# Queries and keys copied head by head from SBUF to SBUF, in place of a way through DRAM

## The chip, the cores and the metric

The kernel runs on the 8 cores of one Trainium2 chip. Each core takes two of the four 128-row tiles of one of the four sequences. The metric is the device time in microseconds (us) of the slowest core.

## The reference

A transformer layer on x of shape (4, 512, 1024), float32. Biases are small random numbers, and weights of the feed-forward part are whole numbers from -127 to 127 held as int32.

```python
# attention: 32 heads of 32
q, k, v = split(layernorm(x) @ w_qkv.T + b_qkv)
scores = q @ k.T / sqrt(32) + slopes[h] * (key_position - 511)
attn = softmax(where(query_position >= key_position, scores, -1e9))
x = x + layernorm((attn @ v) @ w_out.T + b_out)
# feed-forward, 2752 wide
y = layernorm(x)
h = silu(y @ w_gate.T * s_gate) * (y @ w_up.T * s_up)
x = x + layernorm(h @ w_down.T * s_down)
```

## The kernel before, in words

A core holds one sequence (512 tokens) and owns two of its query tiles, 256 rows. All products are made in float32r with each operand split into a high part and the rest (low), three passes (`PASSES`) high x high, high x low, low x high, summed in PSUM. So a projection of 128 outputs over 1024 inputs is 24 matmuls of 8 chunks each pass.

The 32 heads are 8 groups of `HPG` = 4. A group's queries (s = 0, 256 columns) and keys (s = 1, 512 columns) are an *item*, numbered 2g + s. An item goes this way:

- SyncE (SP) loads its 512 KB of weights into one of three buffers (`load_wqk`, L263 to L266), when the item three before it is projected.
- GpSimd (POOL) splits the weights (`split_wqk`, L1163 to L1168: `w_hi`, then `w_lo`).
- TensorE (PE) projects it in 24 matmuls (`queries_keys`, L426 to L447), with the outputs of the four heads on partitions 0-31, 32-63, 64-95 and 96-127.
- ScalarE (ACT) adds the bias and writes `qk_f` (`queries_keys_out`, L703 to L711).
- GpSimd splits `qk_f` into `qk_parts`, high (L1177) then low (L1179), in `split_qk`. There is one `qk_parts` tile for queries and one for keys, so an item's split waits until the tile's last content has left.
- SyncE (`stack`, L274 to L295) brings the parts into the stacked tiles `q_stack` and `k_stack`, double-buffered by group.

The stacked tiles are what lets one matmul do a head's three passes. Partitions 0-31, 32-63 and 64-95 hold three pieces of one head (queries: high, low, high; keys: high, high, low), partitions 96-97 two rows for the ALiBi term, and the free dimensions are head and token. Contracting 98 partitions (L538) gives the scores with the position term. The heads, which lie on partitions after the projection, have to move to the free dimension, and only a DMA moves data between partitions here. Before the change SyncE wrote each part of an item to a DRAM buffer `qk_dram` (L282, L284), waited until it had landed, and loaded it back in the order (d, head, token) in three DMAs of 32 partitions (L294), one for each piece.

SyncE issues all DMAs of the kernel in the order of its program: first the inputs, weights of the values' first half (`load_wv`) and three items' weights, then for items 0, 1 and 2: load the weights three items ahead, `stack(item)`. The first two quarters of the values' second half (`wv_raw`) are issued ahead of item 2. Then a loop over the heads m = 0 to 31. At each odd m it does `stack` for item (m + 7) // 2 - 1 (item 3 at m = 1, item 12 at m = 19, item 15 at m = 25), followed by the weights three items ahead (the last, item 15's, after item 12's stack at m = 19). At m = 1 two more `wv_raw` loads follow. From m = 16 on one 512 KB piece of the output weights (`wo_raw`, L337) is issued at each m.

TensorE's heads loop (L528 to L571) has a step for each head m: scores of head m (2 matmuls, L538), half of the fill work, transposes of the probabilities of head m - 1 (L546), the other half of the fill, and probabilities x values of head m - 2 (L567). The fill is the projection of later items (L445, 12 matmuls a step up to m = 24), the second half of the values (L421, 8 matmuls a step from m = 4 to m = 15), and later the output projection (L491). At the first head of a group TensorE waits until both stacked tiles of the group are full (L534, L535). VectorE (DVE) subtracts the mask and takes the row maximum (L989), ScalarE takes the exponential (L747) and evacuates the transposes (L754), VectorE makes their low part (L1011).

GpSimd's own order in the same steps: two `wv_hi` splits at m = 0 and two at m = 2 (L1202, each waits for its `wv_raw` load), then at odd m `split_qk` of that step's item and `split_wqk` of the item two after it.

After the heads: output projection, norm and residual, transposes, and the feed-forward part of 22 tiles, whose weights SyncE loads after the attention.

Of the kernel before, what the change touches and what calls it, by code (L numbers as in the profile page):

```python
# [7 lines left out]
F32, F32R, I32 = mybir.dt.float32, mybir.dt.float32r, mybir.dt.int32  # L8
# [3 lines left out]
P = 128  # L12
BATCH, SEQ, DIM = 4, 512, 1024
HEADS, HD = 32, 32
# [38 lines left out]
SCALE = HD ** -0.5  # L53
EXACT = 1 << 12
EXACT_BITS = int(np.float32(EXACT).view(np.int32))
STACK = (16 * (PASSES + 1), 16 * PASSES)

FIRST_NORM = TT
SECOND_NORM = FIRST_NORM + SLOTS
# [21 lines left out]
def build(nc, x, mask_in, k_rows, q_rows, w_qk, w_v, b_qk, b_v, w_out, b_out,  # L81
          w_gu, w_gu_last, w_down, w_down_last, s_gu, s_gu_last, s_down, ident_in, out):
    q_rows_dram = nc.dram_tensor("q_rows_dram", [GROUPS, 2, HPG * QW], F32, kind="Internal").ap()
    qk_dram = [[nc.dram_tensor(f"qk_dram{s}_{b}", [P, 2, w], F32, kind="Internal").ap() for b in range(2)]
               for s, w in enumerate((QW, SEQ))]
    k_rows_dram = nc.dram_tensor("k_rows_dram", [2, HPG * SEQ], F32, kind="Internal").ap()
    ctx = ExitStack()
    with ctx:
# [13 lines left out]
        def sem(name):  # L102
            return ctx.enter_context(nc.semaphore(name))
# [107 lines left out]
        qk_done, qk_out = sem("qk_done"), sem("qk_out")  # L211
        qk_hi_ready = [sem(f"qk_hi_ready{s}") for s in range(2)]
        qk_lo_ready = [sem(f"qk_lo_ready{s}") for s in range(2)]
        hi_spilled = [[sem(f"hi_spilled{s}_{n}") for n in range(2)] for s in range(2)]
        lo_spilled = [[sem(f"lo_spilled{s}_{n}") for n in range(2)] for s in range(2)]
        stacked = [[sem(f"stacked{s}_{n}") for n in range(2)] for s in range(2)]
        scores_done, max_ready, exp_done = sem("scores_done"), sem("max_ready"), sem("exp_done")
        p_tr, pt_hi_ready, pt_lo_ready = sem("p_tr"), sem("pt_hi_ready"), sem("pt_lo_ready")
        av_done, av_lo_out, o_sum_out, o_added = sem("av_done"), sem("av_lo_out"), sem("o_sum_out"), sem("o_added")
# [24 lines left out]
        def wait(eng, s, value):  # L244

            if value > 0:
                eng.wait_ge(s, value)
# [14 lines left out]
        def _(sp):  # L262
# [11 lines left out]
            def stack(item):  # L274


                g, s = divmod(item, 2)
                b = g % 2

                wait(sp, stacked[s][b], STACK[s] * (g // 2))  # L280
                sp.wait_ge(qk_hi_ready[s], g + 1)
                sp.dma_start(qk_dram[s][b][:, 0, :], qk_parts[s][:, 0, :].bitcast(F32)).then_inc(hi_spilled[s][b], 16)  # L282
                sp.wait_ge(qk_lo_ready[s], g + 1)
                sp.dma_start(qk_dram[s][b][:, 1, :], qk_parts[s][:, 1, :].bitcast(F32)).then_inc(lo_spilled[s][b], 16)  # L284

                wait(sp, scores_done, SLOTS * HPG * (g - 1))
                if s == 0:
                    sp.dma_start(q_stack[b][3 * HD:3 * HD + 2, :, :].rearrange("p h t -> p (h t)").bitcast(F32),
                                 q_rows_dram[g]).then_inc(stacked[s][b], 16)
                dst = (q_stack, k_stack)[s][b]  # L290
                for part, pieces in enumerate(((((0, 2), (1,)), ((0, 1), (2,)))[s])):
                    sp.wait_ge((hi_spilled, lo_spilled)[part][s][b], 16 * (g // 2 + 1))
                    for piece in pieces:
                        sp.dma_start(dst[HD * piece:HD * piece + HD, :, :].bitcast(F32),  # L294
                                     qk_dram[s][b][:, part, :].rearrange("(h d) t -> d h t", d=HD)).then_inc(stacked[s][b], 16)  # L295

            for n in range(OH):
                sp.dma_start(x_in[0][:, n * N:(n + 1) * N], x[0:P, n * N:(n + 1) * N]).then_inc(x0_loaded[n], 16)
# [103 lines left out]
        def _(pe):  # L402
# [125 lines left out]
            for m in range(LAST):  # L528
                g, hh = divmod(m, HPG)
                for i in range(SLOTS):  # L530
                    if m < HEADS:
                        if hh == 0 and i == 0:

                            for s in range(2):  # L534
                                pe.wait_ge(stacked[s][g % 2], STACK[s] * (g // 2 + 1))  # L535

                        wait(pe, max_ready, SLOTS * (m - 1) + i + 1)
                        nc.tensor.matmul(s_bank[i][:, 0:WIDTH[i]], q_stack[g % 2][0:3 * HD + 2, hh, i * P:(i + 1) * P],  # L538
                                         k_stack[g % 2][0:3 * HD + 2, hh, 0:WIDTH[i]], start=True, stop=True).then_inc(scores_done, 1)
                fill(m, 0)  # L540
                for i in range(SLOTS):
                    if 0 <= m - 1 < HEADS:
                        pe.wait_ge(exp_done, SLOTS * (m - 1) + i + 1)
                        wait(pe, pt_lo_ready, SLOTS * (m - 2) + i + 1)
                        for j in range(WIDTH[i] // P):
                            tr = nc.tensor.transpose(tr_bank[i][:, j * P:(j + 1) * P],  # L546
                                                     probs[(m - 1) % 2][:, START[i] + j * P:START[i] + (j + 1) * P], ident[:])
                        tr.then_inc(p_tr, 1)
                fill(m, 1)
                if 0 <= m - 2 < HEADS:  # L550

                    n = m - 2
                    half, hv = divmod(n, VHEADS)
                    parts = slice(0, 3) if n % 2 == 0 else slice(2, 5)
                    pe.wait_ge(pt_lo_ready, SLOTS * (n + 1))
                    pe.wait_ge(v_lo_ready, TT * (half + 1))
                    if n == 0:
                        pe.wait_ge(zeros_ready, 4)

                    wait(pe, o_added, n)  # L560
                    wait(pe, o_sum_out, n)
                    for kb in range(TT):
                        for part, pt in enumerate((pt_hi, pt_lo)):

                            first = PT_START[0] + kb if kb * P < WIDTH[0] else 0
                            second = PT_START[1] + kb
                            mm = nc.tensor.matmul(av_bank[0:3 * HD, 0:QW].rearrange("p (t q) -> p t q", q=P),  # L567
                                                  v_st[half][:, kb, hv // 2, parts, :].rearrange("p a d -> p (a d)"),
                                                  pt[n % 2][:, first:second + 1:second - first, :],
                                                  start=(kb == 0 and part == 0), stop=(kb == TT - 1 and part == 1))  # L570
                    mm.then_inc(av_done, 1)  # L571
# [560 lines left out]
        def _(pool):  # L1132
# [37 lines left out]
            def split_qk(item):  # L1170
                g, s = divmod(item, 2)
                pool.wait_ge(qk_out, 2 * g + s + 1)

                if g:
                    pool.wait_ge(hi_spilled[s][(g - 1) % 2], 16 * ((g - 1) // 2 + 1))
                    pool.wait_ge(lo_spilled[s][(g - 1) % 2], 16 * ((g - 1) // 2 + 1))
                nc.gpsimd.tensor_scalar(qk_parts[s][:, 0, :], qk_f[s][:], 1.0, 1.0, ALU.mult, ALU.mult).then_inc(qk_hi_ready[s], 1)  # L1177
                pool.wait_ge(qk_hi_ready[s], g + 1)
                nc.gpsimd.tensor_tensor(qk_parts[s][:, 1, :], qk_f[s][:], qk_parts[s][:, 0, :].bitcast(F32), ALU.subtract).then_inc(qk_lo_ready[s], 1)  # L1179
# [126 lines left out]
```

## Time and profile before

| | us |
|---|---|
| median of 3 runs | 391.3 (387.41, 391.3, 391.63) |
| the profiled execution | 388.48 |
| its span, slowest core (core 0) | 386.7 |
| spans of cores 0 to 7 | 386.7, 386.4, 381.5, 384.5, 385.1, 381.6, 379.8, 383.5 |
| busy on core 0: TensorE matmul | 346.5 (90%) |
| VectorE, ScalarE, GpSimd | 257.9, 207.5, 129.0 |

The span is the time from a core's first to its last instruction; the execution's own time is 1.8 us more. In the rows below, PE is TensorE's matmuls, PEld its weight loads, SPq SyncE's issuing of DMAs. L538 is line 538 of the kernel. A figure in square brackets at the end of a row is the idle time of the engine just ahead of it and what ended it; "issue" means that the profile shows nothing that it waited for. The granted clock of TensorE is a share of 2.4 GHz.

### The profile page before, as it was taken

Reading aid. Unit: us, or ns where it says so; the run is one execution under the profiler, and the core shown is the slowest. Engines: PE = TensorE matmul, PEld = TensorE weight load, DVE = VectorE, ACT = ScalarE, POOL = GpSimd, SP = SyncE. Lnnn points to the kernel's source line nnn. Section 1 sums busy time; section 2 is a strip of 40 time slices with the busy share of each in tenths; the row PEclk is TensorE's granted clock in tenths of the full one; section 3 lists DMA queues with packets and bytes.
Section 4 is the critical chain, followed back from the end, with each engine's and each line's share of the span. In section 5 each row is a group of like instructions: output and inputs, shape, how many; then the busy total and the mean of one; then the engine's idle time right before and its main releaser. Section 6 shows DMA issues by size and latency. Waiting matters only on the chain.

```text
span 386.7 us, 6078 instructions; the slowest of 8 cores (379.8 to 386.7 us)
## 1 busy us (share of the span) xinstructions
PE 346.5 (90%) x2128; PEld 304.6 (79%) x2128; DVE 257.9 (67%) x473; ACT 207.5 (54%) x359; POOL 129.0 (33%) x111
## 2 busy tenths in 40 slices
PE   2599979699999999998599988979999999999991
PEld 1388868589888888987477767779999999999970
DVE  4595013657656666767358784999988668767654
ACT  1522115436554655867277953675866656755431
POOL 0729646066553244655644720230000000000002
PEclk9999998879999999999699999999999999999997
DMA  7940686757417266578859322599999979750003
GB/s 167 358 135 2 153 207 238 184 139 216 149 55 165 96 188 181 137 204 246 220 158 281 121 78 86 162 298 335 340 346 340 371 264 317 254 187 2 0 1 114
DMA packets 25276, 72.43 MB, mean 187 GB/s; under 512 B 3429, under 2 KB 8693, under 8 KB 22550
## 3 DMA queue, kind: packets, MB, share of 16 engines
q1 hardware_dynamic: 25242, 71.99, 60.2%
q8 instruction: 19, 0.31, 0.4%
q14 instruction: 15, 0.12, 0.1%
HBM read 64.64 MB, written 7.42 MB: 186 GB/s over the span
## 4 chain that ended last, share of the span: by engine, by line
PE 70%; DMA 9%; DVE 7%; issue 6%; ACT 3%; POOL 2%; SPq 1%; POOLq 0%; DVEq 0%; ACTq 0%
PE bank L636 21%; PE bank L445 13%; PE bank L660 10%; PE bank L421 9%; PE bank L567 5%; PE bank L546 4%; DMA qk_dram<-qk_parts 3%; DMA w_raw<-in_w_qk 3%; PE bank L491 2%; PE bank L538 2%; DMA wv_raw<-in_w_v 2%; DVE bn L873 2%; DMA k_stack<-qk_dram 2%; ACT pt_hi L754 1%; DVE probs L989 1%
## 5 line engine op out<-in xcount | busy, mean ns | idle before, releaser
L1011 DVE TENSOR_TENSOR pt_lo<-bank,pt_hi 128x256 fp32r<-128x256 f32 x64 | 35.6, 558 | 39.0 <-ACT pt_hi L754 37.7
L1139 POOL TENSOR_TENSOR rstd<-var_eps,neg_half 128x1 f32<-128x1 f32 x10 | 5.9, 589 | 153.5 <-DVE var_eps L876 153.4
L955 DVE TENSOR_REDUCE w_max<-gu_raw 128x1 f32<-128x1024 int32 (+1 forms) x44 | 52.0, 1185 | 0.0
L747 ACT ACTIVATE probs<-probs,neg_max 128x256 f32<-128x256 f32 x64 | 37.8, 613 | 24.9 <-DVE neg_max L989 23.1
L989 DVE CUSTOM_DVE_ANT_0 probs<-bank,mask 128x256 f32<-128x256 f32 x64 | 33.1, 552 | 23.0 <-PE bank L538 21.7
L636 PE MATMUL bank<-yt_hi,gu_hi 128*128 128x256 f32 x336 | 47.1, 283 | 0.7 <-ACT yt_hi L784 0.7
L636 PE MATMUL bank<-yt_lo,gu_hi 128*128 128x256 f32 x336 | 47.2, 283 | 0.0
L636 PEld LDWEIGHTS bank<-yt_hi,gu_hi 128*128 128x128 f32 x336 | 44.4, 191 | 2.3 <-ACT yt_hi L784 0.9
L772 ACT ACTIVATE gu_hi<-gu_raw 128x1024 fp32r<-128x1024 int32 (+1 forms) x44 | 44.9, 1030 | 0.4 <-DMA gu_raw<-in_w_gu 0.4
L636 PEld LDWEIGHTS bank<-yt_lo,gu_hi 128*128 128x128 f32 x336 | 43.3, 192 | 0.0
L1168 POOL TENSOR_TENSOR w_lo<-w_raw,w_hi 128x1024 fp32r<-128x1024 f32 x16 | 38.5, 2406 | 1.3
L660 PE MATMUL bank<-wd_hi,h_hi 128*128 128x512 f32 x88 | 34.0, 392 | 0.7 <-DVE h_hi L1073 0.7
L567 PE MATMUL bank<-pt_hi,v_st 128*96 128x256 f32 x128 | 31.9, 282 | 3.1 <-DVE o_t L1004 3.0
L754 ACT ACTIVATE pt_hi<-bank 128x256 fp32r<-128x256 f32 x64 | 29.0, 485 | 9.8 <-PE bank L546 9.0
L660 PE MATMUL bank<-wd_hi,h_lo 128*128 128x512 f32 x84 | 33.0, 393 | 0.0
L567 PE MATMUL bank<-pt_lo,v_st 128*96 128x256 f32 x128 | 31.5, 280 | 0.0
L735 ACT ACTIVATE av_lo<-bank 32x256 f32<-32x256 f32 x32 | 12.0, 376 | 33.6 <-PE bank L567 33.2
L445 PE MATMUL bank<-xt_hi,w_lo 128*128 128x512 f32 (+1 forms) x128 | 29.7, 360 | 0.0
L445 PE MATMUL bank<-xt_lo,w_hi 128*128 128x512 f32 (+1 forms) x128 | 29.6, 359 | 0.0
L445 PE MATMUL bank<-xt_hi,w_hi 128*128 128x512 f32 (+1 forms) x128 | 28.0, 346 | 1.3 <-POOL w_hi L1166 1.3
L546 PE MATMUL bank<-ident,probs 128*128 128x128 f32 x192 | 27.5, 278 | 0.8 <-DVE pt_lo L1011 0.7
L796 ACT ACTIVATE silu_g<-bank,scale_gu 128x256 f32<-128x256 f32 (+1 forms) x22 | 10.4, 472 | 32.7 <-PE bank L636 32.1
(101 smaller groups left out, 697.9 us busy)
## 6 DMA issues: line engine op xcount, KB each, us to landing
gu_raw<-in_w_gu SPq DMA_DIRECT2D x21, 1024.0 KB, 10.4
wd_raw<-in_w_down SPq DMA_DIRECT2D x21, 512.0 KB, 11.8
w_raw<-in_w_qk SPq DMA_DIRECT2D x16, 512.0 KB, 6.9
k_stack<-qk_dram SPq DMA_DIRECT2D x24, 256.0 KB, 5.7
wv_raw<-in_w_v SPq DMA_DIRECT2D x8, 512.0 KB, 8.9
qk_dram<-qk_parts SPq DMA_DIRECT2D x16, 256.0 KB, 2.3
wo_raw<-in_w_out SPq DMA_DIRECT2D x8, 512.0 KB, 8.0
q_stack<-qk_dram SPq DMA_DIRECT2D x24, 128.0 KB
```

The costliest lines, as they stand in the source:

```text
L421: mm = nc.tensor.matmul(dst[:], xs[:, c, t * P:(t + 1) * P], ws[:, c, :], start=(r == 0), stop=(r == VP - 1))
L445: mm = nc.tensor.matmul(dst, ws[:, c, :], src, start=(r == 0), stop=(r == PASSES * KC - 1))
L546: tr = nc.tensor.transpose(tr_bank[i][:, j * P:(j + 1) * P], probs[(m - 1) % 2][:, START[i] + j * P:START[i] + (j + 1) * P], ident[:])
L567: mm = nc.tensor.matmul(av_bank[0:3 * HD, 0:QW].rearrange("p (t q) -> p t q", q=P), v_st[half][:, kb, hv // 2, parts, :].rearrange("p a d ...
L636: mm = nc.tensor.matmul(dst, ws[:, w, c, :], ys[:, c, :], start=(k == 0 and c == 0), stop=(k == len(passes) - 1 and c == KC - 1))
L660: mm = nc.tensor.matmul(o_bank[t][n][:], hs[0:count, t * P:(t + 1) * P], ws[0:count, n * N:(n + 1) * N], start=(j == 0 and k == 0), stop=( ...
L747: nc.scalar.activation(pr, pr, ACT.Exp, bias=neg_max[:, m % 2, i:i + 1], scale=-1.0).then_inc(exp_done, 1)
L772: nc.scalar.activation(gu_hi[j % GU_RING][at], gu_raw[n][at], ACT.Copy).then_inc(gu_hi_ready, 1)
L955: nc.vector.tensor_reduce(top, src, AX.XY if w < 2 else AX.X, ALU.max, apply_absolute_value=True).then_inc(seen, 1)
L989: nc.vector.tensor_tensor_reduce(out=probs[m % 2][:, at], in0=s_bank[i][:, 0:WIDTH[i]], in1=mask[:, at], scale=1.0, scalar=3e38, op0=ALU.a ...
L1011: nc.vector.tensor_tensor(pt_lo[n % 2][at], tr_bank[i][:, 0:WIDTH[i]].rearrange("p (j q) -> p j q", q=P), pt_hi[n % 2][at].bitcast(F32), A ...
L1168: nc.gpsimd.tensor_tensor(w_lo[n][:], w_raw[n][:], w_hi[n][:].bitcast(F32), ALU.subtract).then_inc(w_lo_ready[n], 1)
```

## The change

The DRAM buffers `qk_dram` and the spills into them go. `stack` copies from `qk_parts` to the stacked tile directly, with one DMA for each head and piece: 8 for the high part (two pieces of queries 0 and 2, or keys 0 and 1, by four heads), 4 for the low part. A copy has 32 partitions and 256 (queries) or 512 (keys) float32 in each, 32 or 64 KB. Each head of each stacked tile has a semaphore of its own, so TensorE waits at each head for that head's three query and three key copies only; the position rows of the queries (`rows_q`) are waited for once a group. SyncE's wait for older scores, which protects the stacked tile, now stands ahead of everything in `stack`; GpSimd's wait ahead of overwriting `qk_parts` is for the copies to have landed, in place of the spills.

```diff
-STACK = (16 * (PASSES + 1), 16 * PASSES)
+STACK = 16 * PASSES
...
-    qk_dram = [[nc.dram_tensor(f"qk_dram{s}_{b}", [P, 2, w], F32, kind="Internal").ap() for b in range(2)]
-               for s, w in enumerate((QW, SEQ))]
...
-        hi_spilled = [[sem(f"hi_spilled{s}_{n}") for n in range(2)] for s in range(2)]
-        lo_spilled = [[sem(f"lo_spilled{s}_{n}") for n in range(2)] for s in range(2)]
-        stacked = [[sem(f"stacked{s}_{n}") for n in range(2)] for s in range(2)]
+        rows_q = [sem(f"rows_q{n}") for n in range(2)]
+        stacked = [[[sem(f"stacked{s}_{n}_{h}") for h in range(HPG)] for n in range(2)] for s in range(2)]
...
-                wait(sp, stacked[s][b], STACK[s] * (g // 2))
-                sp.wait_ge(qk_hi_ready[s], g + 1)
-                sp.dma_start(qk_dram[s][b][:, 0, :], qk_parts[s][:, 0, :].bitcast(F32)).then_inc(hi_spilled[s][b], 16)
-                sp.wait_ge(qk_lo_ready[s], g + 1)
-                sp.dma_start(qk_dram[s][b][:, 1, :], qk_parts[s][:, 1, :].bitcast(F32)).then_inc(lo_spilled[s][b], 16)
-
                 wait(sp, scores_done, SLOTS * HPG * (g - 1))
                 if s == 0:
                     sp.dma_start(q_stack[b][3 * HD:3 * HD + 2, :, :].rearrange("p h t -> p (h t)").bitcast(F32),
-                                 q_rows_dram[g]).then_inc(stacked[s][b], 16)
+                                 q_rows_dram[g]).then_inc(rows_q[b], 16)
                 dst = (q_stack, k_stack)[s][b]
                 for part, pieces in enumerate(((((0, 2), (1,)), ((0, 1), (2,)))[s])):
-                    sp.wait_ge((hi_spilled, lo_spilled)[part][s][b], 16 * (g // 2 + 1))
-                    for piece in pieces:
-                        sp.dma_start(dst[HD * piece:HD * piece + HD, :, :].bitcast(F32),
-                                     qk_dram[s][b][:, part, :].rearrange("(h d) t -> d h t", d=HD)).then_inc(stacked[s][b], 16)
+                    sp.wait_ge((qk_hi_ready, qk_lo_ready)[part][s], g + 1)
+                    for h in range(HPG):
+                        for piece in pieces:
+                            sp.dma_start(dst[HD * piece:HD * piece + HD, h, :].bitcast(F32),
+                                         qk_parts[s][HD * h:HD * h + HD, part, :].bitcast(F32)).then_inc(stacked[s][b][h], 16)
...
-                        if hh == 0 and i == 0:
-
+                        if i == 0:
+                            if hh == 0:
+                                pe.wait_ge(rows_q[g % 2], 16 * (g // 2 + 1))
                             for s in range(2):
-                                pe.wait_ge(stacked[s][g % 2], STACK[s] * (g // 2 + 1))
+                                pe.wait_ge(stacked[s][g % 2][hh], STACK * (g // 2 + 1))
...
                 if g:
-                    pool.wait_ge(hi_spilled[s][(g - 1) % 2], 16 * ((g - 1) // 2 + 1))
-                    pool.wait_ge(lo_spilled[s][(g - 1) % 2], 16 * ((g - 1) // 2 + 1))
+                    for h in range(HPG):
+                        pool.wait_ge(stacked[s][(g - 1) % 2][h], STACK * ((g - 1) // 2 + 1))
```

## Rows read from the trace of the kernel before

**Rows 1.** The page's chain of waits that ended last, by line.

```profile
PE bank L636 21%; PE bank L445 13%; PE bank L660 10%; PE bank L421 9%; PE bank L567 5%; PE bank L546 4%; DMA qk_dram<-qk_parts 3%; DMA w_raw<-in_w_qk 3%; PE bank L491 2%; PE bank L538 2%; DMA wv_raw<-in_w_v 2%; DVE bn L873 2%; DMA k_stack<-qk_dram 2%; ACT pt_hi L754 1%; DVE probs L989 1%
```

**Rows 2.** Timeline, core 0, TensorE: start, duration, line, idle time before.

```profile
57.21 0.67 PE L538 MATMUL bank<-k_stack,q_stack 98*128 98x256 f32 x2 [2.07 <-DMA k_stack<-qk_dram]
...
76.51 0.98 PE L538 MATMUL bank<-k_stack,q_stack 98*128 98x256 f32 x2 [3.83 <-issue]
...
83.57 1.09 PE L421 MATMUL bank<-wv_hi,xt_hi 128*128 128x512 f32 x4
...
166.28 0.59 PE L538 MATMUL bank<-k_stack,q_stack 98*128 98x256 f32 x2 [0.27 <-issue]
179.91 1.62 PE L445 MATMUL bank<-xt_hi,w_hi 128*128 128x512 f32 x6 [1.31 <-POOL w_hi L1166]
189.27 0.98 PE L538 MATMUL bank<-k_stack,q_stack 98*128 98x256 f32 x2 [4.76 <-issue]
```

**Rows 3.** Timeline, core 0, SyncE's DMA issues.

```profile
47.04 0.34 SPq L282 DMA_DIRECT2D qk_dram<-qk_parts  x1
...
69.68 0.91 SPq L272 DMA_DIRECT2D wv_raw<-in_w_v  x2
...
111.48 0.34 SPq L282 DMA_DIRECT2D qk_dram<-qk_parts  x1
...
115.35 0.43 SPq L266 DMA_DIRECT2D w_raw<-in_w_qk  x1
...
163.21 0.33 SPq L282 DMA_DIRECT2D qk_dram<-qk_parts  x1
...
173.04 0.43 SPq L266 DMA_DIRECT2D w_raw<-in_w_qk  x1
```

**Rows 4.** Stretches, core 0: length, busy PE PEld DVE ACT POOL, clock, DMA share, GB/s.

```profile
58.00:62.00 4.00, 4.00 (x13) 3.09 (x13) 0.65 (x4) 1.23 (x2) 1.41 (x2) 0.63 0.89 332
76.00:82.00 6.00, 5.49 (x17) 4.38 (x18) 1.54 (x5) 1.29 (x3) 3.73 (x5) 0.54 0.56 213
84.00:156.00 72.00, 72.00 (x450) 63.62 (x448) 48.23 (x110) 40.41 (x86) 33.31 (x28) 1.00 0.53 146
188.00:194.00 6.00, 4.73 (x15) 3.98 (x16) 1.86 (x6) 1.61 (x3) 1.81 (x1) 0.50 0.72 223
```

**Rows 5.** The spill's tile view, core 0: ns to issue, min/median/max.

```profile
L282 SPq DMA_DIRECT2D qk_dram<-qk_parts x16: 326/338/782, 39.7 to 198.8; - x16
```

**Rows 6.** The page's DMA issues: count, KB each, us to landing.

```profile
k_stack<-qk_dram SPq DMA_DIRECT2D x24, 256.0 KB, 5.7
...
qk_dram<-qk_parts SPq DMA_DIRECT2D x16, 256.0 KB, 2.3
...
w_max_row<-w_max_p SPq DMA_DIRECT2D x1, 0.5 KB, 2.0
```

**Rows 7.** Timeline, core 0, GpSimd around items 3 and 13.

```profile
60.38 1.05 POOL L1202 TENSOR_SCALAR wv_hi<-wv_raw 128x1024 fp32r<-128x1024 f32 x1 [5.91 <-DMA wv_raw<-in_w_v]
...
63.64 1.29 POOL L1179 TENSOR_TENSOR qk_parts<-qk_f,qk_parts 128x512 fp32r<-128x512 f32 x1
...
77.76 1.04 POOL L1202 TENSOR_SCALAR wv_hi<-wv_raw 128x1024 fp32r<-128x1024 f32 x1 [9.33 <-DMA wv_raw<-in_w_v]
...
172.86 0.62 POOL L1177 TENSOR_SCALAR qk_parts<-qk_f 128x512 fp32r<-128x512 f32 x1 [1.32 <-ACT qk_f L710]
```

**Rows 8.** Timeline, core 4, TensorE's first scores of groups 0, 1 and 6.

```profile
57.47 0.59 PE L538 MATMUL bank<-k_stack,q_stack 98*128 98x256 f32 x2 [1.92 <-DMA k_stack<-qk_dram]
...
75.33 0.59 PE L538 MATMUL bank<-k_stack,q_stack 98*128 98x256 f32 x2 [3.73 <-issue]
...
187.54 0.98 PE L538 MATMUL bank<-k_stack,q_stack 98*128 98x256 f32 x2 [3.25 <-issue]
```

**Rows 9.** Stretches, core 4, columns as in rows 4.

```profile
76.00:80.00 4.00, 4.00 (x14) 3.14 (x13) 1.19 (x5) 1.24 (x2) 3.09 (x4) 0.57 0.53 210
186.00:194.00 8.00, 6.46 (x23) 5.37 (x24) 3.33 (x9) 3.16 (x5) 3.04 (x3) 0.59 0.78 245
```

## The prediction

> **What bounds the kernel now.** First the chain of waits by line [rows 1]: the matmuls lead it. Two DMA steps that the change touches stand in it, the copy of the split queries and keys to DRAM (3% of the span) and the key load back into the stacked tile (2%). The reader is to see that such steps are on the path at all, since a transfer hidden behind matmuls would not be there.
>
> Then the places: TensorE's timeline of the slowest core [rows 2]. Before the first scores of a group of four heads it stood idle at groups 0, 1 and 6: 2.07, 3.83 and 4.76 us. One more idle time, 1.31 us, waited for the split of the last projection weights.
>
> Third, what SyncE did then [rows 3]. The spill of item 12 (queries of group 6) was issued at 163.21. SyncE waits for it to land before it issues the loads back, and comes to the next weight load only at 173.04. That spill lay behind three 512 KB weight loads in the same DMA engines. The keys of group 6 are then one round trip late, and so are the weights behind the 1.31 us.
>
> Fourth, the stretches by window [rows 4]. From 84 to 156 us TensorE is busy 72 of 72 us: there the path is matmuls, and nothing on SyncE or the DMA engines can be won. After each of the three idle times the granted clock is 0.50 (1.2 GHz, the lower of its two levels) for some microseconds. What that costs is the busy time in the stretch times one minus the granted clock. Core 0: 4.00 x 0.37 + 5.49 x 0.46 + 4.73 x 0.50 = 1.5 + 2.5 + 2.4 = 6.4 us.
>
> So 11.97 us of idle time and 6.4 us of low clock, 18.4 us, hang on the stacked tiles on core 0.
>
> **The change part by part.**
>
> *Bytes and counts.* Before, an item (a group's queries or keys) was two spills and three loads back, 5 DMAs and 0.625 MB (queries) or 1.25 MB (keys); after, 12 copies and 0.375 or 0.75 MB. Over 16 items that is 80 DMAs and 15 MB against 192 DMAs and 9 MB. The 6 MB less are worth nothing from 84 to 156 us, where the DMA engines are busy 0.53 of the time [rows 4].
>
> *Issue on SyncE.* Spills were issued in 326/338/782 ns (min/median/max) [rows 5]. The copies have a quarter of the rows; I take the median, 0.34 us, and keep both ends. Twelve cost 4.1 us (3.9 to 9.4). The items of the calm stretch come every (163.21 - 111.48) / 5 = 10.3 us [rows 3], so even the upper end fits. SyncE's next weight load came 3.87 us after the start of item 7 (111.48 to 115.35); after the change 4.1 us. The wait for the spill's landing goes and the issues take its place, so in calm stretches the weights arrive as before.
>
> *Landing.* No row shows a copy of 32 rows from SBUF to SBUF. Nearest: 2.0 us for the one small SBUF to SBUF transfer, 2.3 us for a 256 KB spill read from SBUF, 5.7 us for the key load, which writes 32 rows [rows 6]. I take 2.3 (source in SBUF), ends 2.0 and 5.7. I assume that transfers overlap: a 64 KB copy each 0.34 us is 190 GB/s, and the core moved 332 GB/s from 58 to 62 us [rows 4]. Here a rule of the Trainium skill speaks against the change: "DMA: Bandwidth & Descriptors", Rules for kernel authors, wants small transfers merged, since under 64 KB the cost is mostly overhead; "SBUF — State Buffer", The DMA setup-cost knee, puts that at about 2 us per transfer. Paid once per batch, it is my 2.3; paid for each copy, an estimate by that page is 12 x 2 = 24 us per item. It is rival 4.
>
> *Group 0.* The high keys are ready at 47.04, when SyncE issues their spill [rows 3]; eight high copies take 2.7 us, the low part being ready meanwhile (the subtraction takes 1.29 us [rows 7]). Head 0 needs the ninth copy: 47.04 + 2.7 + 0.34 + 2.3 = 52.4. TensorE's own work before the scores ends at 57.21 - 2.07 = 55.1 [rows 2]. The wait is gone, with 2.7 us to spare (with 5.7 us of landing it would be 0.7 late).
>
> *Group 1.* TensorE would come at 76.51 - 3.83 - 2.07 - 1.5 (low clock) = 69.1. GpSimd splits item 3 after two pieces of the value weights, the first at 60.38. With their loads as late as before the high keys are ready at 63.6 [rows 7], and the ninth copy lands at 63.6 + 2.7 + 0.34 + 2.3 = 68.9. That is just in time. The 0.75 MB of item 1's key load no longer lies ahead of those weights; at 332 GB/s [rows 4] that gives up to 2.3 us more. I take no wait.
>
> *Group 6.* SyncE is through with item 12 at 163.21 + 0.3 + 4.1 = 167.6, so the last projection weights leave at 167.6 and not 173.04 [rows 3]: the 1.31 us go. Item 13's high keys are ready at 172.86 + 0.62 = 173.5 [rows 7], the ninth copy lands at 178.8, and TensorE comes at 189.27 - 4.76 - 1.31 = 183.2. Gone with 4.4 us to spare.
>
> *Moved waits.* GpSimd now overwrites the split tiles only when the copies of the item before have landed, and those copies stand behind SyncE's wait for older scores. Items of one kind come 2 x 10.3 = 20.6 us apart, and the copies are in after 4.1 + 2.3 = 6.4. Behind its four waits lie weight splits, and GpSimd is idle most of the time. I count 0; were a copy late, the projections would be late with it. TensorE has two waits per head instead of two per group. The one small gap before scores for which the profile names no releaser is 0.27 us [rows 2], so 28 heads x 0.27 = 7.6 us is the upper end; the lower is 0. Groups 2 to 5 and 7 begin with two waits and no idle time in the list, so I take 0.
>
> *After the heads* nothing changes: the chain of output projection, norms and feed-forward moves forward as a block.
>
> *Sum, core by core.* The slowest core decides, and cores differ. I read the same rows on each. Core 4: waits 1.92 + 3.73 + 3.25 = 8.9 [rows 8], clock 4.00 x 0.43 + 6.46 x 0.41 = 4.4 [rows 9], 13.3 in all, so 385.1 becomes 371.8. The others, in order from core 0: 368.3, 368.4, 369.1, 370.1, (371.8), 368.3, 367.8, 369.2. That spans of 379.8 to 386.7 come together within 4 us once these waits are taken out speaks for the reading: they are what makes cores differ. Slowest core 371.8, plus 1.8 (388.48 - 386.7) gives 373.6 against the profiled 388.48. That execution lies 2.8 below the median of 391.3; if the 2.8 are longer waits of the same kind they go too, if not they stay. I add half, 1.4: 375.0.
>
> **Rivals.**
>
> 1. *Forecast: all three waits go*, 375.0; its own range 370 to 379.
>
> 2. *The wait moves to the value weights' second half.* These loads are issued behind item 3's stack, GpSimd splits them before item 4, and TensorE reads them in head 4. Before, they were issued at 69.68 and split from 77.76, 8.1 us later, hidden behind the 3.83 us. After: issued at 67.7 in the late case, plus 8.1 landing, two pieces of 1.05 us and about 1 us between them: 78.4. TensorE reads them 83.57 - 76.51 - 2.5 = 4.6 us into head 4, at 73.7 to 74.2 [rows 2, 3, 7]. A wait of 4 us and its 2.5 of clock: 381.5. Against it: the late case has w_v's first half as late as before, and without key loads from DRAM both halves should land sooner.
>
> 3. *Copies stick behind weight loads*, as item 12's spill did: 8.5 us to land. Group 6: 173.5 + 3.0 + 8.5 = 185.0, 1.8 late, and 2.4 of clock. Group 1: 63.6 - 2.5 + 3.0 + 8.0 = 72.1 or so, 2.5 to 3 late, and 2.5 of clock. Together 9.1: 384.1. For it: those spills. Against: by 173.5 the weights issued at 167.6 have had 6 us, and the total is less.
>
> 2 and 3 at once are 15.6 us, 390.6, no change.
>
> 4. *The copies pay their landing one after another* (the other side). Place: the DMA engines, every item. Price: at 2.0 us each, 24 us per item against 10.3. From item 2 on, 14 items x 13.7 = 192 us: about 580. It decides from 10.3 / 12 = 0.86 us per copy; at head 0 from (57.21 - 47.04 - 2.0) / 9 = 0.9. Against it: weight loads and spills overlap in this trace, several in flight at once [rows 3, 4]. For it: each copy ends in a semaphore of its own, and this trace has no run of small ones. The skill's rule in the paragraph on landing would give this.
>
> That the change does not do what it says I rule out: the round trip through DRAM is simply not issued.
>
> **How the numbers follow.** Forecast 0.50; rival 2 0.20; rival 3 0.13; both, 0.08; rival 4 0.09. A measurement of this kernel can tell about 1% (391.3 +- 3.9) from no change. Faster: 0.50 + 0.20 + 0.13 = 0.83; within 1%: 0.08; slower: 0.09. The low end is the sum with the whole 2.8 gone and shorter DMA queues elsewhere, 368; the high end takes in rivals 2 and 3 alone with a little over, 386. That leaves out 0.17 above and little below.
>
> **What would show it.** Right: no idle time over 1 us before the scores of groups 0, 1 and 6, granted clock 1.00 from 54 to 200 us, core spans within some 4 us of each other, SyncE issues near 0.34 us, copies landing in 2 to 3 us in calm stretches, last projection weights issued about 4 us after item 12's parts. Rival 2: GpSimd's third value-weight split after TensorE's head 4 has begun, and idle time at the value matmuls. Rival 3: copies landing in 6 us or more at groups 1 and 6. Wrong altogether: copies spaced by more than 0.86 us on SyncE or at their landings, with idle time before every group.

## The result and the profile after

| | before | after |
|---|---|---|
| median of 20 runs each | 390.0 us | 392.4 us |
| the profiled execution | 388.48 | 392.3 |
| slowest core, its span | core 0, 386.7 | core 2, 390.5 |
| spans of cores 0 to 7 | above | 384.8, 390.0, 390.5, 385.4, 388.8, 384.4, 389.1, 385.1 |

After over before is 1.0066, interval 1.0044 to 1.0088: slower by 0.7%, clear of noise but small. In some executions the cores of a die run at a lower granted clock and take some per cent longer; the ratios and mean spans here leave those out. The forecast of 375.0 (368 to 386) had the sign wrong, and the time measured lies outside its range. The round trip through DRAM did go. The page has "HBM read 64.64 MB, written 7.42 MB" before and this after:

```profile
HBM read 55.20 MB, written 1.13 MB: 144 GB/s over the span
```

The page's chain by engine, then by line (compare [rows 1]), and two of its DMA issues (compare [rows 6]):

```profile
PE 58%; issue 10%; DMA 8%; SPq 7%; DVE 7%; POOL 6%; ACT 3%; POOLq 0%; DVEq 0%; ACTq 0%
...
PE bank L629 21%; PE bank L653 10%; PE bank L413 8%; PE bank L437 8%; SPq L286 7%; DMA w_raw<-in_w_qk 4%; PE bank L560 4%; PE bank L483 2%; PE bank L539 2%; DMA wv_raw<-in_w_v 2%; DMA k_stack<-qk_parts 2%; DVE probs L982 1%; PE bank L531 1%; ACT pt_hi L747 1%; DVE bn L866 1%
```

```profile
k_stack<-qk_parts SPq DMA_DIRECT2D x96, 64.0 KB, 2.0
...
q_stack<-qk_parts SPq DMA_DIRECT2D x96, 32.0 KB, 1.9
```

The spill's 3% is gone, and SyncE's own issuing (SPq L286) stands in its place with 7%. The copies land in 2.0 us, the low end of the landings weighed. What they cost to issue is in the tile view of `k_stack` (core 2, the answer to [rows 5]) and in SyncE's timeline on core 2:

```profile
L286 SPq DMA_DIRECT2D k_stack<-qk_parts x96: 507/591/1812, 48.4 to 209.5; - x96
```

```profile
40.21 7.51 SPq L286 DMA_DIRECT2D q_stack<-qk_parts  x12
47.77 0.59 SPq L263 DMA_DIRECT2D w_raw<-in_w_qk  x1
48.40 7.48 SPq L286 DMA_DIRECT2D k_stack<-qk_parts  x12
55.92 2.00 SPq L269 DMA_DIRECT2D wv_raw<-in_w_v  x2
57.96 0.43 SPq L263 DMA_DIRECT2D w_raw<-in_w_qk  x1
...
58.77 8.14 SPq L286 DMA_DIRECT2D q_stack<-qk_parts  x12
66.96 8.05 SPq L286 DMA_DIRECT2D k_stack<-qk_parts  x12
75.05 1.08 SPq L269 DMA_DIRECT2D wv_raw<-in_w_v  x2
...
169.90 7.78 SPq L286 DMA_DIRECT2D q_stack<-qk_parts  x12
177.73 0.58 SPq L263 DMA_DIRECT2D w_raw<-in_w_qk  x1
...
179.35 9.73 SPq L286 DMA_DIRECT2D k_stack<-qk_parts  x12
```

A copy takes 0.59 us to issue and not 0.34. Twelve take 7.5 to 9.7 us, and from 40 to 76 us and again from 158 to 190 us SyncE has no pause over 0.5 us. It is full there. The longer rows hold single issues of up to 1.8 us or a short pause. Part of what waits for that is two engines away. GpSimd and TensorE on core 2:

```profile
63.16 1.05 POOL L1195 TENSOR_SCALAR wv_hi<-wv_raw 128x1024 fp32r<-128x1024 f32 x1 [5.63 <-DMA wv_raw<-in_w_v]
...
68.20 1.04 POOL L1159 TENSOR_SCALAR w_hi<-w_raw 128x1024 fp32r<-128x1024 f32 x1
```

```profile
69.39 2.90 PE L437 MATMUL bank<-xt_hi,w_hi 128*128 128x512 f32 x6 [4.30 <-POOL w_hi L1159]
...
84.08 0.73 PE L413 MATMUL bank<-wv_hi,xt_hi 128*128 128x512 f32 x2 [1.43 <-POOL wv_hi L1195]
...
192.59 0.98 PE L531 MATMUL bank<-k_stack,q_stack 98*128 98x256 f32 x2 [3.09 <-DMA k_stack<-qk_parts]
```

The first two pieces of the value weights are issued at 55.92. In the kernel before, core 2 issued them and split the first here:

```profile
50.83 0.91 SPq L272 DMA_DIRECT2D wv_raw<-in_w_v  x2
...
58.29 1.04 POOL L1202 TENSOR_SCALAR wv_hi<-wv_raw 128x1024 fp32r<-128x1024 f32 x1 [3.80 <-DMA wv_raw<-in_w_v]
...
63.25 1.05 POOL L1166 TENSOR_SCALAR w_hi<-w_raw 128x1024 fp32r<-128x1024 f32 x1
```

So issue is 5.09 us later, the split of the value weights 4.87, and `w_hi`, which stands behind them in GpSimd's program, 4.95. TensorE waits 4.30 us for `w_hi`, where before it stood 2.05 us ahead of the first scores of group 1. A low clock follows, as in [rows 4] (stretch of core 2, columns as there):

```profile
66.00:74.00 8.00, 4.61 (x14) 3.86 (x15) 2.82 (x7) 2.09 (x5) 5.53 (x4) 0.67 0.36 88
...
104.00:150.00 46.00, 46.00 (x281) 40.34 (x280) 28.34 (x67) 25.68 (x54) 22.21 (x20) 1.00 0.36 101
```

The account of the whole attention is the start of each group's first scores, in us:

| group | 0 | 1 | 2 | 4 | 5 | 6 | 7 |
|---|---|---|---|---|---|---|---|
| core 2 before | 55.47 | 72.60 | 97.83 | 144.94 | 161.19 | 183.37 | 205.14 |
| core 2 after | 55.55 | 76.69 | 103.76 | 150.87 | 167.14 | 192.59 | 214.22 |
| core 0 before | 57.21 | 76.51 | 102.47 | 149.57 | 166.28 | 189.27 | 210.42 |
| core 0 after | 55.09 | 75.56 | 102.04 | 149.15 | 165.41 | 188.11 | 207.01 |

Core 2 loses 4.0 us up to group 1, 1.8 up to group 2, nothing from there to group 5, and 3.3 at group 6. That is 9.1 us, and its span grew by 9.0. Core 0, which had waited longest before, gains 3.4 and ends 1.9 earlier.

The table compares one execution with one other. Which core waits longest changes from execution to execution: a core's span scatters by 2 to 3.5 us (standard deviation), and over 34 executions of the kernel before all eight cores have nearly the same mean, 383.8 to 384.6. Over 19 of the changed kernel it is 385.4 to 388.3. So the mean core lost 2.5 us (384.2 to 386.7) and the slowest core of an execution 2.8 (387.9 to 390.7). The two cores show where time is lost and won, not how much a core loses as a rule.

At group 6 the late weights reach TensorE by a second way, through GpSimd and VectorE (core 2, all engines):

```profile
172.54 1.05 POOL L1159 TENSOR_SCALAR w_hi<-w_raw 128x1024 fp32r<-128x1024 f32 x1 [7.29 <-DMA w_raw<-in_w_qk]
...
176.55 0.82 DVE L970 SCALAR_TENSOR_TENSOR o_lo<-o_t,bias_v,o_hi 128x256 fp32r<-128x256 f32 x1 [4.82 <-POOL o_hi L1213]
...
179.03 0.33 PE L560 MATMUL bank<-pt_hi,v_st 128*96 128x256 f32 x1 [2.99 <-DVE o_t L997]
```

GpSimd stands idle 7.29 us for the weights of item 14, issued at 166.70 (155.84 before). Its next piece of work, the high part of the attention output (`o_hi`, L1213), is late by that. VectorE waits for it (4.82 us) and is late with `o_t`, and TensorE waits 2.99 us for VectorE. This wait is 1.9 to 3.0 us on all eight cores. In the profile before, the longest of this kind between groups 5 and 6 was 1.15 us (core 7). Most of core 2's 3.3 us is in these waits: idle time of 1.35 (`w_hi`), 2.99, 0.98 (`qk_f`) and 3.09 us (stacked tile), 8.4 in all against 5.76 before. The low clock that follows costs as much as before (a granted clock of 0.71 in the 10 us from group 6's start, 0.69 before).

### The profile page after: what moved, and what is told of

It is laid out like the page before. It is cut to its first block, busy times and chain, and to the rows that moved or that the text cites. A ratio compares the mean times of both kernels' runs of the same rounds, so it can differ in the third digit from the quotient of the medians.

```text
span 390.5 us, 6223 instructions; the slowest of 8 cores (384.4 to 390.5 us)
## 1 busy us (share of the span) xinstructions
PE 347.3 (89%) x2128; PEld 303.9 (78%) x2128; DVE 259.2 (66%) x473; ACT 208.1 (53%) x359; POOL 129.8 (33%) x111
## 4 chain that ended last, share of the span: by engine, by line
PE 58%; issue 10%; DMA 8%; SPq 7%; DVE 7%; POOL 6%; ACT 3%; POOLq 0%; DVEq 0%; ACTq 0%
PE bank L629 21%; PE bank L653 10%; PE bank L413 8%; PE bank L437 8%; SPq L286 7%; DMA w_raw<-in_w_qk 4%; PE bank L560 4%; PE bank L483 2%; PE bank L539 2%; DMA wv_raw<-in_w_v 2%; DMA k_stack<-qk_parts 2%; DVE probs L982 1%; PE bank L531 1%; ACT pt_hi L747 1%; DVE bn L866 1%
## 5 line engine op out<-in xcount | busy, mean ns | idle before, releaser
L437 PE MATMUL bank<-xt_hi,w_hi 128*128 128x512 f32 (+1 forms) x128 | 30.1, 364 | 7.3 <-POOL w_hi L1159 6.3
L437 PEld LDWEIGHTS bank<-xt_hi,w_hi 128*128 128x128 f32 x128 | 21.2, 198 | 11.0 <-issue 5.9
L539 PE MATMUL bank<-ident,probs 128*128 128x128 f32 x192 | 28.3, 282 | 0.8 <-DVE pt_lo L1004 0.7
L437 PE MATMUL bank<-xt_hi,w_lo 128*128 128x512 f32 (+1 forms) x128 | 28.9, 354 | 0.0
L437 PE MATMUL bank<-xt_lo,w_hi 128*128 128x512 f32 (+1 forms) x128 | 28.6, 350 | 0.0
```

The lines of the kernel that those rows point to most:

```text
L437: mm = nc.tensor.matmul(dst, ws[:, c, :], src, start=(r == 0), stop=(r == PASSES * KC - 1))
L539: tr = nc.tensor.transpose(tr_bank[i][:, j * P:(j + 1) * P], probs[(m - 1) % 2][:, START[i] + j * P:START[i] + (j + 1) * P], ident[:])
```

## The experiments

**What a copy costs to issue.** Kernel without the layer (the outputs are zeros), with runs of 12 DMAs of one kind each:

```diff
+sp.dma_start(near1[32 rows, 256 f32], src[96:128, 0:256])   # L47; L53: 512 f32
+sp.dma_start(rows128[:, 256 f32], src[:, 0:256])            # L68
+sp.dma_start(d32[32 rows, 256 f32], src[32 rows, 0:256])    # L73: to DRAM; L78: 128 rows
+sp.dma_start(from_dram[32 rows, 256 f32], d128[0:32, 0:256])  # L83: from DRAM
+sp.wait_ge(done, 16 * (k + 1))                              # L94: each after the last has landed
+act.dma_start(...); pool.dma_start(...)                     # L118, L126: the first copy, other engines
```

> No attention is computed: SyncE issues batches of 12 DMAs that differ in one thing each (both ends in SBUF or one in DRAM; 1, 32, 64 or 128 rows; 1 or 2 KB a row; spaced by a wait for landing or back to back), then ScalarE and GpSimd issue 12 each; the output is zeros. The changed kernel's copies took 0.51 to 0.59 us each to issue. Theory A, both ends in SBUF cost it: every SBUF to SBUF batch 0.5 to 0.6 us whatever its rows, SBUF to DRAM and DRAM to SBUF of 32 rows 0.33. Theory B, few rows cost it: all batches of 32 rows 0.5 to 0.6, those of 128 rows 0.33. Theory C, a backlog in the queue holds SyncE: 0.33 where spaced, 0.6 only back to back.

The tile views, ns to issue (min/median/max):

```profile
L47 SPq DMA_DIRECT2D near<-src x12: 507/575/625, 5.8 to 13.8; - x12
L53 SPq DMA_DIRECT2D near<-src x12: 507/575/577, 15.7 to 23.8; - x12
...
L68 SPq DMA_DIRECT2D rows<-src x12: 465/586/587, 48.4 to 58.0; - x12
L73 SPq DMA_DIRECT2D d<-src x12: 302/418/422, 60.1 to 67.2; - x12
L78 SPq DMA_DIRECT2D d<-src x12: 319/438/454, 68.8 to 77.2; - x12
...
L94 SPq DMA_DIRECT2D spaced<-src x12: 507/507/562, 112.1 to 132.1; - x12
...
L118 ACTq DMA_DIRECT2D by_act<-src x12: 515/597/598, 160.4 to 168.4; - x12
L126 POOL DMA_DIRECT2D by_pool<-src x12: 496/498/628, 170.6 to 177.7; - x12
```

```profile
L83 SPq DMA_DIRECT2D from_dram<-d x12: 303/418/421, 79.3 to 86.9; - x12
```

With both ends in SBUF a DMA takes 0.51 to 0.59 us (medians), whether it has 32 or 128 rows and one or two KB in each. With one end in DRAM and 32 or 128 rows it takes 0.42 to 0.44 (medians; the shortest 0.30). Theory A came true, with a part for theory C: an issue after the last has landed takes 0.51 us, one right behind another 0.58 (`near`). So the spill row was the wrong kind twice over. Its 0.34 us were those of a DMA with one end in DRAM, issued by itself. Both ends in SBUF bring it to 0.51, and the row of twelve to 0.59.

**Half the copies, the same bytes.** Heads 0 and 2 are copied with a head's data twice, so heads 1 and 3 compute on the data of heads 0 and 2:

```diff
-for h in range(HPG):
+for h in range(0, HPG, 2):
...
-    sp.dma_start(dst[..., h, :], qk_parts[s][...])
+    sp.dma_start(dst[..., h:h + 2, :], qk_parts[s][...].to_broadcast([HD, 2, (QW, SEQ)[s]]))
```

> From the changed kernel: 6 copies an item in place of 12, each writing one head's part to both heads of a pair, so bytes and descriptors stay and the number of issues halves (heads 1 and 3 of a group compute with the queries and keys of 0 and 2). Theory 1, SyncE's issue time is what ate the gain: SyncE is done with an item in 3.5 to 4.5 us, weights are in time again, and the time falls to 372 to 381, about the forecast. Theory 2, the copies' data (32 rows at each end) or the later release of the split tiles ate it: within 1% of the changed kernel, 389 to 396.

Measured 376.7 us, ratio to before 0.964 (0.957 to 0.971). SyncE on core 0, and the cores:

```profile
47.22 3.82 SPq L286 DMA_DIRECT2D k_stack<-qk_parts  x6
51.08 1.07 SPq L269 DMA_DIRECT2D wv_raw<-in_w_v  x2
```

```profile
core 0: 376.6 us, clock 0.974
...
core 2: 369.6 us, clock 0.991
...
core 4: 374.6 us, clock 0.974
```

Six copies take 3.8 us, close to the 4.1 that the forecast gave twelve. Then the forecast's sum nearly comes true: six cores have spans of 366.9 to 369.9, where it gave 367.8 to 371.8. Over four executions the slowest core has 374.0 in the mean, where the forecast of 375.0 stands for 373.2. On core 0 TensorE never waits for the stacked tiles, and for `w_hi` 0.2 us. The bytes and rows are those of the change and the semaphores the same in kind, so what the change lost goes with the number of DMAs. That their issue is the cost, and not their landing, is what the burdened kernel below and the landings of 2.0 us say.

Cores 0 and 4 end 7.0 and 5.0 us behind core 2, at a mean clock of 0.974. Core 0 is 2.9 us behind core 2 at group 7 (194.79 against 191.87). The other 4.1 us are low clock after the heads. From 215 to 230 and from 230 to 250 us core 0 has 13.89 us busy at 0.81 and 17.66 at 0.83, together 5.6 us by the forecast's way of counting; core 2 has 1.00 and 17.65 at 0.91, 1.6 us. Why the clock is lower there is open, and the cores that it strikes change with the execution.

**The weight loads ahead of the copies**, twelve copies an item:

```diff
+load_wqk(RING)
+stack(0, RING + 1)        # loads item 4's weights between the high and the low part
+load_wv(1, 0, KC // 4)
+stack(1, RING + 2)
+stack(2)                 # from item 3 on: load_wv, load_wqk, then stack(item)
```

> From the changed kernel: the same 12 copies an item, but each weight load is issued ahead of the copies (at items 0 and 1 between the high and the low ones), and so are the value weights. Theory 1, the loss comes through loads that SyncE reaches late: TensorE's idle time for w_hi and wv_hi, 4 to 7 us a core, falls below 1.5, and the time to 381 to 387. Theory 2, the copies themselves come late to TensorE: the wait for w_hi turns into one for the stacked tiles of equal length, 390 to 395.

Measured 391.3 us, 1.005 (1.001 to 1.009). TensorE's waits on core 2:

```profile
PE bank L533 <- DMA k_stack<-qk_parts: 16.2, 3, 7.8
```

As the second theory had it, the waits for `w_hi` are gone and the stacked tiles are late instead (first scores at 62.88 and not 55.55). Order moves the lateness between two users of a full queue, and the time stays.

**The kernel before, burdened.** Seven SBUF to SBUF DMAs of 128 bytes more for each item, in `stack`, to no use:

```diff
+for k in range(7):
+    sp.dma_start(spare[32:64, 7 * item + k, :], ident[0:32, 0:1]).then_inc(spare_done, 16)
```

> From the kernel before: SyncE issues 7 more DMAs an item, each 32 rows of 4 bytes from SBUF to SBUF, behind the spills, so it is busy as many times as in the changed kernel but the bytes do not change. Theory 1, issue time alone costs: 7 x 0.6 = 4.2 us an item, TensorE gets waits for w_hi and longer ones for the stacked tiles, 396 to 410. Theory 2, issue time on SyncE is slack: 389 to 393, as before.

Measured 408.2 us, 1.050 (1.044 to 1.056). SyncE on core 3, and TensorE's waits there:

```profile
49.35 4.24 SPq L289 DMA_DIRECT2D spare<-ident  x7
```

```profile
PE bank L544 <- issue: 11.5, 2, 6.0
PE bank L544 <- DMA k_stack<-qk_dram: 6.5, 1, 6.5
```

DMAs that move next to nothing cost 5%. By the medians of the page the other transfers landed no later than before (5.6 us for the key load and 6.3 for the projection weights, against 5.7 and 6.9), so in the main it is their issue that costs. At the start some landings are longer (5.6 us against 4.3 for the key load, core 3, 44 to 60 us), and that part is not separated. Of the two waits that I expected, the longer ones for the stacked tiles came; `w_hi` had none on core 3 and 1.8 us on core 2.

**A second queue.** Heads 2 and 3 are issued by ScalarE, first in the order of the change, then with the weight loads ahead of the copies:

```diff
-for h in range(HPG):
+for h in range(HPG // 2):
...
+def stack_rest(item):      # on ScalarE, once per item behind queries_keys_out
+    for h in range(HPG // 2, HPG):
+        ...
+        act.dma_start(dst[..., h, :], qk_parts[s][...])
```

> From the changed kernel: the same 12 copies an item with the same bytes, but ScalarE issues the six of heads 2 and 3, SyncE only those of heads 0 and 1, so each has 6 x 0.6 = 3.6 us an item. Theory 1, SyncE's issue time is the limit: the time falls to 372 to 380, as with half the issues. Theory 2, the number of copies is the limit wherever they are issued (the DMA engines, or ScalarE's own time takes it): 386 to 395.

> From the two queues kernel: weight loads, and the second half of the value weights, issued ahead of the item's copies from item 3 on. Theory 1: with SyncE at 3.6 us an item its loads are no longer late, so the order is worth little, within 1% of the two queues kernel. Rival: loads ahead of copies fill the DMA engines before group 6, the copies land behind them, and it is 2 to 6 us slower.

Measured 401.1 us, 1.026 (1.020 to 1.033), and 397.8, 1.021 (1.015 to 1.026). The forecast of 372 to 380 for the first missed, and the time is above its rival's 386 to 395 too. The second stays within 1% of the first, as its first theory said. ScalarE's timeline and waits on core 2:

```profile
58.02 4.68 ACTq L717 DMA_DIRECT2D q_stack<-qk_parts  x6
62.76 1.12 ACT L757 ACTIVATE probs<-probs,neg_max 128x256 f32<-128x256 f32 x2 [6.13 <-issue]
...
66.61 4.09 ACTq L717 DMA_DIRECT2D k_stack<-qk_parts  x6
70.74 1.12 ACT L757 ACTIVATE probs<-probs,neg_max 128x256 f32<-128x256 f32 x2 [4.53 <-issue]
```

```profile
ACT av_lo L745 <- issue: 42.0, 10, 7.0
```

While it issues, ScalarE does no exponential: six copies are 4.1 to 4.7 us between two of them. In the last row "issue" means that it waited for nothing that the profile shows, and 42.0 us of that stand ahead of `av_lo`, where the copies of most items are issued. By the Trainium skill, "DMA: Bandwidth & Descriptors", Issuing engines are not separate DMA queues, starting DMAs from several engines only saves the sequencer's time to start them, "usually small relative to the DMA itself". In this trace it is not small: a copy takes 0.6 us to issue and 2.0 us to land, landings overlap and issues do not, and twelve take 7.5 us to issue.

**Heads 2 and 3 by GpSimd**, which is busy a third of the time:

```diff
+stack_rest(item)           # on GpSimd (pool.dma_start), behind its split of the next weights
```

> From the changed kernel: the same 12 direct copies an item, but GpSimd issues the six of heads 2 and 3 behind its next weight split (12 issues measured 0.50 us each there), SyncE those of heads 0 and 1. Neither engine is on the path for most of the span. Theory 1, issue time on an engine that others wait for is the whole loss: 372 to 381, near the kernel with half the issues, and no long waits at groups 0, 1 and 6. Rival: GpSimd's 3 us an item make its splits of weights or of later items late, or VectorE holds its descriptor writes up: 384 to 396, with TensorE waiting for w_hi.

Measured 392.9 us, 1.008 (1.005 to 1.011), no better than the change: the forecast of 372 to 381 missed, and the rival's 384 to 396 holds it. On core 0 group 6 begins at 178.27 (188.11 in the change), but group 7 only at 203.42 (207.01), so group 6 takes 6.3 us longer. Six copies take GpSimd 3.0 us, four times out of four on core 3 from 160 to 195 us, so VectorE did not hold them up there. From 160 to 215 us, on core 3 as on core 0, TensorE waits for GpSimd's own splits:

```profile
PE bank L483 <- POOL wo_lo L1223: 3.0, 1, 3.0
```

The low clock behind that wait costs 2.7 us on core 0 (3.90 us busy at 0.66, 11.32 at 0.88), where the change has none. The wait that the rival named first, for `w_hi`, has 2.6 us on core 3 and on the slowest core, 7.

**Both ways mixed.** Items 1, 2, 3, 12 and 13, where the waits of before stood, go directly, the others through DRAM. Loads stand between the heads' copies. The control is the same kernel with no item direct:

```diff
+DIRECT = {1, 2, 3, 12, 13}      # control: set()
...
+if item not in DIRECT:
+    # spills and loads back, as before
...
+stack(1, {1: lambda: load_wv(1, 0, KC // 4), 2: lambda: load_wqk(RING + 2)})
```

> From the changed kernel: items 1, 2, 3, 12 and 13 go by direct copies, all copies of a head before the next head's, the other eleven through DRAM as in the kernel before, with weight loads ahead of an item's stack. Theory 1: the round trip is late only at groups 0, 1 and 6, and SyncE has 7.5 us for an item there if it has time elsewhere: 371 to 380. Rival: at the start three items of direct copies fill SyncE from 47 to 71 us all the same, TensorE waits there, 383 to 392.

> The hybrid kernel with no item direct: all go through DRAM as in the kernel before, only the loads are ahead of an item's stack. It tells what the hybrid's order is worth by itself. Theory 1: the three waits for the stacked tiles stay, the wait for the last weights goes, 386 to 391. Rival: the order is what helps, and it is near the hybrid's time.

Measured 384.6 us, 0.985 (0.979 to 0.992), and 397.9, 1.020 (1.015 to 1.025). The mixture was expected at 371 to 380 and gains less, at the rival's number: before group 1 TensorE still waits 2.5 us on core 1 and 5.0 on core 3 for direct copies. The control was expected at 386 to 391, and missed: its order alone costs 2%, with the round trips late. TensorE's waits on core 6 of the control:

```profile
PE bank L562 <- DMA k_stack<-qk_dram: 19.8, 4, 9.3
```

So five direct items are worth 13 us in this order.

**The mixture with GpSimd's help**, and with the loads behind item 1's copies instead of between them; then with items 11 and 15 direct as well (item 15 all by SyncE, on semaphores of its own):

```diff
+DIRECT = {1, 2, 3, 11, 12, 13, 15}
+SHARED = {1, 2, 3, 11, 12, 13}   # heads 2 and 3 of these are issued by GpSimd
```

> From the hybrid kernel: its five direct items get heads 2 and 3 issued by GpSimd. Theory 1: SyncE has 3.7 instead of 7.5 us for each of items 1, 2 and 3, the wait of 2.5 to 3.8 us before group 1 goes, 373 to 381. Rival: the DRAM items around them stay late at group 6 (2 to 4 us before the scores), 380 to 385, as the hybrid.

> From the hybrid kernel with GpSimd's half (380.2 us): the keys of groups 5 and 7 (items 11 and 15) go direct too, item 11's heads 2 and 3 by GpSimd, item 15 by SyncE alone, with semaphores of its own. There it still waited 2.3 to 2.6 us for keys from DRAM at group 5 on some cores and up to 1.7 at group 7. Theory 1: these waits go and SyncE and GpSimd have room for seven direct items: 375 to 379. Rival: SyncE's and GpSimd's added issues make the output weights or their splits late behind group 5, as in the kernel with GpSimd's half in every item: 380 to 385.

Measured 380.2 us, 0.974 (0.970 to 0.978), and 377.1 us, 0.970 (0.966 to 0.974). Both are as forecast (373 to 381, which the rival's 380 to 385 overlaps, and 375 to 379). Both compute the whole layer and beat both kernels. Which part of the step from 384.6 to 380.2 is GpSimd's help and which the order of the loads is not separated. TensorE's waits on the slowest core of the second:

```profile
PE bank L472 <- POOL w_hi L1196: 1.4, 1, 1.4
...
PE bank L568 <- DMA k_stack<-qk_parts: 0.7, 1, 0.7
```

Of the waits for stacked tiles and projection weights 2.1 us are left there.

## Why the prediction was wrong

- **The step that failed is "Issue on SyncE".** It priced a copy with the median of the spills, 0.34 us, kept 9.4 us an item as the upper end, and reasoned from the number of rows. Measured: 0.51 to 0.59 us, and 7.5 to 9.7 us for twelve with the gaps between them. The number of rows does not matter, the two ends do, and a place right behind another issue adds 0.07 us. The trace of before had one DMA with both ends in SBUF, and its landing stood in [rows 6]. Its issue time was in the same trace, in SyncE's timeline on core 0, and was not read:

```profile
372.08 0.56 SPq L385 DMA_DIRECT2D w_max_row<-w_max_p  x1
```

  By it twelve copies are 6.7 us at least.
- **"Even the upper end fits" failed with it**, since 10.3 us is a mean over six items from 111 to 163 us, and the waits stand elsewhere. TensorE's items come faster at both ends of the attention: from group 4 to group 5 core 2 took 16.25 us before, 8.1 an item, and in the half-copies kernel group 0 to 1 took 14.3, 7.2 an item. One item on SyncE, copies and loads, took 8.2 to 10.4 us between 40 and 76 us and 9.5 to 11.8 between 158 and 190 us (core 2, from the start of one item's copies to the start of the next). In the calm stretch it has 11.8 us an item (23.55 a group), and there core 2 keeps its pace, with TensorE busy 46 of 46 us. At the ends of the attention it does not fit. The sum had the right rows for a mean and used it at the peaks.
- **Group 0: right.** The wait is gone (55.09 on core 0, forecast 55.1), but not with the 2.7 us to spare of the forecast: on core 2 head 0's last key copy, the ninth, is issued at 53.39 and lands in 2.0 us, 0.2 us ahead of the scores at 55.55.
- **Group 1: the keys' wait went, and a wait for `w_hi` came**, 3.0 to 5.2 us on every core. The forecast took the value weights to be loaded "as late as before" at the latest. They were 5 us later on core 2, behind 24 copies.
- **Group 6: wrong by the same term.** The wait for the stacked tile, forecast as gone with 4.4 us to spare, stayed at 1.5 to 3.1 us on every core, and the wait through GpSimd and VectorE (1.9 to 3.0 us) came on top; the forecast looked at no engine between. Item 12's copies began at 167.61 on core 0 and at 169.90 on core 2, not at 163.21, since item 11's and the loads behind them were in the way. The last projection weights left at 176.36 and 177.73, not 167.6, and even later than the 173.04 of [rows 3]. Item 13's copies then stood directly behind these weights. DMA issues of core 2, 176 to 190 us, with the median landing:

```profile
k_stack<-qk_parts SPq DMA_DIRECT2D x12, 64.0 KB, 6.4
```

- **Landing in calm stretches, overlap, moved waits and clock: right.** 2.0 us against 2.3. No wait came from GpSimd's later overwriting or from TensorE's two waits a head, as the half-copies kernel shows, and with the waits its low clock of groups 1 and 6 went: 1.00 on core 0 from 54 to 80 and 168 to 200 us. That the waits "are what makes cores differ" holds for one execution; the means of the eight cores hardly differ.
- **The rivals.** Rival 2 named a real place (1.43 us at the value matmuls, issued at 75.05) and rival 3 a real mechanism (6.4 us to land at group 6, where it said 8.5). At group 1 copies did not stick: item 3's landed in 2.0 us. Both waits came because SyncE issued late (the weights at 177.73 right ahead of item 13's copies), which neither had in its working. Together they would have given 390.6, near the time measured, and they had 0.08. That nearness is luck: the wait of 4 us that rival 2 priced was 1.4, and the waits for `w_hi` and through VectorE are in neither. (Rival 2's sum of times comes to 78.9 and not 78.4, which changes nothing.) Rival 4 failed: landings overlap, as copies leave 0.62 us apart and land in 2.0. What spoke against the change in the Trainium skill, the rule of "DMA: Bandwidth & Descriptors", Rules for kernel authors, to merge small transfers, was right in its direction. The half-copies kernel, which merges in pairs, is 4% faster than the change. Its price is in the queue's issue, not in landings one after another (24 us an item by the estimate, 7.5 to 9.7 measured). The rival that was missing lay between: the issue at 0.6 us, deciding where items come every 7 to 8 us.

## What to carry to other kernels

Price a DMA that is issued many times by its time on the issuing engine, from a row with the same two ends (SBUF to SBUF, or DRAM at one end). Multiply by the count in the densest stretch, where the waits to be removed stand, and add the loads of the same queue: one that is full there moves its lateness to whatever stands behind, whoever it belongs to. Follow a late load through each engine that handles it in order, as work behind it there is late too. More copies and a shorter path can be had together if only the items on the critical path take it.

## What the runs showed of the hardware

- Issue time on SyncE goes by the ends of a DMA: for issues in a row 0.58 to 0.59 us within SBUF and 0.42 to 0.44 with one end in DRAM (medians), the same within 0.02 for 32 and 128 rows, and within SBUF for 32 and 64 KB. For a DMA issued by itself it is shorter, 0.51 within SBUF (spaced issues) and 0.34 to DRAM (the spills).
- It is real time of the engine that issues: 0.60 us on ScalarE, 0.50 on GpSimd, in which neither computes. That decided the three experiments that moved half of the copies to another engine.
- Small copies do not pay their landing in turn: twelve of 64 KB were issued in 7.48 us (core 2, from 48.40 us), and such copies land in 2.0 us each (median of 96).
